# A GRU with block attention on one core: the last add in halves, gamma times cp placed by masked matmuls, the tokens' add moved

**Profiler page.** One profiled execution on the slowest core, in us unless ns is written; L12 is line 12 of the kernel. 1 busy time (PEld: TensorE's weight loads), 2 busy tenths in 40 slices (PEclk: granted clock), 3 DMA queues, 4 the chain that ended last, 5 costly groups with the idle time before them and its releaser, 6 DMA issues.

```text
span 371.8 us, 9814 instructions
## 1 busy us (share of the span) xinstructions
PE 361.5 (97%) x3272; PEld 212.2 (57%) x3272; DVE 266.2 (72%) x1142; ACT 157.6 (42%) x505; POOL 16.6 (4%) x49
## 2 busy tenths in 40 slices
PE   8998999999999999999999999999999999999895
PEld 5545655566665556665556666555666655444572
DVE  2937667677676778676768767676867676888787
ACT  4402325262534344352526263434445255865510
POOL 5013000000000000000000000000000000100100
PEclk9999999999999999999999999999999999999999
DMA  8995544424232322324142323232232412111138
GB/s 285 409 329 138 175 103 147 109 60 101 72 99 71 90 66 62 99 56 113 38 104 48 99 71 99 71 97 71 51 98 60 109 43 71 51 30 33 28 136 317
DMA packets 28101, 40.06 MB, mean 108 GB/s; under 512 B 3121, under 2 KB 19121, under 8 KB 28081
## 3 DMA queue, kind: packets, MB, share of 16 engines
q1 hardware_dynamic: 28080, 39.79, 36.7%
HBM read 19.60 MB, written 4.19 MB: 64 GB/s over the span
## 4 chain that ended last, share of the span: by engine, by line
PE 86%; DMA 5%; DVE 3%; issue 2%; SPq 1%; ACT 1%; POOLq 0%; DVEq 0%; POOL 0%
PE gates_ps L622 42%; PE gi_ps L591 36%; DMA gcx<-in_w_ih_dram 2%; DMA w_hh<-in_w_hh_dram 2%; PE gi_ps L604 1%; PE third_ps L622 1%; PE keys_ps L622 1%; PE fourth_ps L622 1%; SPq L276 1%; PE first_ps L761 1%; PE keys_ps L742 1%; DMA h_tok<-hist 1%; PE gi_ps L695 0%; PE small_ps L761 0%; POOLq L29 0%
## 5 line engine op out<-in xcount | busy, mean ns | idle before, releaser
L622 PE MATMUL gates_ps<-w_hh,turned 128*32 128x384 f32 x1920 | 167.2, 489 | 0.4 <-DVE turned L836 0.3
L622 PEld LDWEIGHTS gates_ps<-w_hh,turned 128*32 128x32 f32 x1920 | 56.4, 109 | 84.7 <-issue 56.0
L591 PE MATMUL gi_ps<-w_ih_hi,xt_hi 128*128 128x384 f32 x240 | 86.8, 363 | 0.0
L591 PE MATMUL gi_ps<-w_ih_hi,xt_lo 128*128 128x384 f32 x240 | 80.7, 338 | 0.0
L591 PE MATMUL gi_ps<-w_ih_lo,xt_hi 128*128 128x384 f32 x240 | 79.7, 334 | 0.0
L478 ACT ACTIVATE rz<-gates_ps 128x256 f32<-128x256 f32 x59 | 22.7, 385 | 128.7 <-PE gates_ps L622 128.7
L898 DVE TENSOR_TENSOR rz<-gates_ps,rz 128x128 f32<-128x128 f32 x59 | 17.2, 292 | 75.7 <-ACT rz L478 75.6
L591 PEld LDWEIGHTS gi_ps<-w_ih_hi,xt_hi 128*128 128x128 f32 x240 | 44.9, 187 | 37.5 <-issue 36.9
L591 PEld LDWEIGHTS gi_ps<-w_ih_lo,xt_hi 128*128 128x128 f32 x240 | 45.1, 188 | 0.0
L591 PEld LDWEIGHTS gi_ps<-w_ih_hi,xt_lo 128*128 128x128 f32 x240 | 44.9, 187 | 0.0
L836 DVE STREAM_TRANSPOSE turned<-hist 128x32 f32<-128x32 f32 x189 | 36.1, 216 | 2.1
(11 more groups left out here) (230 smaller groups left out, 298.1 us busy)
## 6 DMA issues: line engine op xcount, KB each, us to landing
gi<-gi_tok SPq DMA_DIRECT2D x60, 192.0 KB, 3.4
x1t<-in_x_t_dram SPq DMA_DIRECT2D x16, 256.0 KB, 3.3
gcx<-in_x_tok_dram SPq DMA_DIRECT2D x16, 256.0 KB, 3.2
h_tok<-hist SPq DMA_DIRECT2D x64, 64.0 KB, 2.2
out_dram<-gcx SPq DMA_DIRECT2D x16, 256.0 KB, 2.1
gcx<-in_w_ih_dram SPq DMA_DIRECT2D x4, 768.0 KB, 6.6
w_hh<-in_w_hh_dram SPq DMA_DIRECT2D x4, 768.0 KB, 9.4
wo_t<-in_wo_t_dram SPq DMA_DIRECT2D x1, 1024.0 KB, 5.4
```

The source lines that it names most:

```text
L591: mm = pe.matmul(gi_ps[tok][:, 0:G3], a[:, k, :], w[:, k, gi_cols(j)], start=(m == 0), stop=(m == 3 * NJ - 1))
L622: mm = pe.matmul(gates_bank(t)[j * B:(j + 1) * B, P:], before[:, k * B:(k + 1) * B], chunk(w_hh, k, j), start=False, stop=(k == NJ - 1), s ...
```

**Starting point.**

- median of 3 runs: 374.22 us (373.96 to 374.42)
- the profiled execution: 373.8 us
- its span in the profile: 371.8 us
- TensorE matmul, busy: 361.5 us, 97%
- VectorE, busy: 266.2 us, 72%
- ScalarE, busy: 157.6 us, 42%
- GpSimd, busy: 16.6 us, 4%
- the last state is turned (L1033): 342.43 us
- first cross sums on VectorE (L1151): 350.87 us
- first rstd laid (L752): 353.39 us
- fourth finish's wait for TensorE: 0.59 us, until 360.38 us
- last finish (L1181) starts: 368.59 us

**Computes.**

```python
def cell(h, x):
    gi = x @ W_ih + b_ih
    gh = h @ W_hh + b_hh
    r, z = sigmoid(i_r + h_r), sigmoid(i_z + h_z)
    n = tanh(i_n + r * h_n)
    return (1.0 - z) * n + z * h

block_repr = inputs.reshape(B, 8, 8, H).sum(axis=2)
keys = einsum('bnh,kh->bnk', block_repr, Wk)
keys = keys / sqrt(mean(keys * keys) + EPS) * rms_weight
attn = softmax(einsum('bnh,h->bn', keys, q))
attended = einsum('bn,bnh->bh', attn, block_repr)
x = inputs + (attended @ Wo.T)[:, None, :]
out = (x - mean(x)) / sqrt(var(x) + EPS) * ln_gamma + ln_beta
x = x + recurrent(x); x = x + out
```

**Patch.** x1's last add goes from one operation of VectorE, issued beside GpSimd's power, to two: half the columns after the power, the other half after the first cross part. Gamma times `cp` was made as a 128x512 product with a mask that GpSimd had prepared, and laid by one matmul; now it is one 128x128 product, placed by four matmuls whose weights are `same_b` times a column of `own_n`, which ScalarE makes. VectorE adds the last tokens after the second cross part and no longer ahead of the first cross sums; ScalarE's statistics of these tokens, their split and their centring move with it.

```diff
@@ vector engine
             dve.wait_ge(last_sums_ready, 1)
             dve.tensor_scalar(last_var, fourth_ps[:, 0:1], 1.0 / D, EPS, ALU.mult, ALU.add).then_inc(last_var_ready, 1)
+            def add_last_turned(first, end_):
+                tile = x1t[:, NQ - 1, first:end_, :].rearrange("p k (b t) -> p (k b) t", t=Q)
+                return dve.tensor_tensor(tile, tile, turned[:, Q:S, first * B:end_ * B].rearrange("p t c -> p c t"), ALU.add)
             dve.wait_ge(beta_added, NQ)
-            add_turned(NQ - 1, 1)
+            dve.wait_ge(last_rms_ready, 1)
+            add_last_turned(0, 2).then_inc(x1t_half_ready, 1)
             dve.wait_ge(last_weight_ready, 1)
...
             dve.transpose(cp_t, cp).then_inc(cp_t_ready, 1)
+            dve.tensor_tensor(cp_gamma, cp, gamma_rec, ALU.mult).then_inc(gcp_ready, 1)
...
-            dve.wait_ge(gmask_made, 1)
-            dve.tensor_tensor(gcp_own.rearrange("p (j u) -> p j u", j=NJ), gmask,
-                              cp[:, None, :].broadcast_to([P, NJ, P]), ALU.mult).then_inc(gcp_ready, 1)
...
-            add_tokens(NQ - 1)
             cross_own_sums(0)
...
             cross_part(0)
-            split_s2(NQ - Q, NQ)
+            add_last_turned(2, NJ).then_inc(x1t_ready, 1)
             inverse(0)
             spread_rstd(dve, 0)
             cross_own_sums(1)
             cross_part(1)
+            add_tokens(NQ - 1)
             inverse(1)
             spread_rstd(dve, 1)
             finish(0)
             finish(1)
+            split_s2(NQ - Q, NQ)
             finish(2)
...
             spread_rstd(dve, 2)
-            for quad in range(Q, 2 * Q):
-                finish(quad)
             centre_tokens(NQ - 1)
-            for quad in range(2 * Q, NQ):
+            for quad in range(Q, NQ):
                 finish(quad)
@@ scalar engine
+            for j in range(NJ):
+                act.activation(own_same[j], same_b[:], ACT.Copy, scale=own_n[:, j:j + 1]).then_inc(own_same_made, 1)
             act.wait_ge(last_dot_ready, 1)
...
-            token_stats(NQ - 1, stats_trash)
...
             keep_rstd(0)
             root(1)
+            token_stats(NQ - 1, stats_trash)
             act.wait_ge(s2_laid, 2)
@@ tensor engine
             pe.wait_ge(gcp_ready, 1)
-            pe.matmul(gates_ps[:], same_b[:], gcp_own, start=True, stop=True).then_inc(gcp_laid, 1)
+            pe.wait_ge(own_same_made, NJ)
+            for j in range(NJ):
+                mm = pe.matmul(gates_ps[:, j * P:(j + 1) * P], own_same[j], cp_gamma, start=True, stop=True,
+                               skip_group_check=True)
+            mm.then_inc(gcp_laid, 1)
...
             lay_s2(NQ - Q, Q, fourth_ps, 4 * Q)
+            pe.wait_ge(x1t_half_ready, 1)
             pe.wait_ge(x1t_ready, NQ)
             cross_sums(2, 3)
@@ gpsimd
-            pool.wait_ge(gi_tok_ready, T - Q)
-            pool.tensor_tensor(gmask, gamma_rec[:, None, :].broadcast_to([P, NJ, P]),
-                               own_n[:, :, None].broadcast_to([P, NJ, P]), ALU.mult).then_inc(gmask_made, 1)
```

More of the change, by code:

```diff
@@ L96, in gru_block_attention @@
         att_first, att_t, cp, cp_t, cp_sq, cp_beta = (end[:, c * P:(c + 1) * P] for c in range(6))
-        gcp_own, gcp_all, cross_own, rstd_of, stats_trash = (end[:, c * P:(c + 4) * P] for c in range(6, 26, 4))
+        gcp_all, cross_own, rstd_of, stats_trash = (end[:, c * P:(c + 4) * P] for c in range(10, 26, 4))
         cross, var, rstd, rstd_tok, s2c = (end[:, 26 * P + c * NQ:26 * P + (c + 1) * NQ] for c in range(5))
         keys_wq, b_of_tok, att_early, last_part = b_in[:, 0:D], b_in[:, D:D + P], b_in[:, D + P:D + 2 * P], b_in[:, D + 2 * P:D + 3 * P]
-        gmask = b_in[:, 2 * D:3 * D].rearrange("p (j u) -> p j u", j=NJ)
+        cp_gamma = b_in[:, 2 * D:2 * D + P]
+        own_same = [end[:, (28 + j) * P:(29 + j) * P] for j in range(NJ)]
         w_stage = gcx[:, 0:12, :].rearrange("p q n -> p (q n)").rearrange("p (k n) -> p k n", k=NJ)
@@ L126, in gru_block_attention @@
             sem("warmed"), sem("pe_warmed"), sem("bias_summed"), sem("first_laid"), sem("first_seeded"))
-        wq_ready, beta_turned, gmask_made, step_made = (
-            sem("wq_ready"), sem("beta_turned"), sem("gmask_made"), sem("step_made"))
+        wq_ready, beta_turned, own_same_made, step_made = (
+            sem("wq_ready"), sem("beta_turned"), sem("own_same_made"), sem("step_made"))
         w_hi_ready, w_lo_ready, b_in_ready = sem("w_hi_ready"), sem("w_lo_ready"), sem("b_in_ready")
@@ L136, in gru_block_attention @@
         x1t_ready, part_ready, beta_added = sem("x1t_ready"), sem("part_ready"), sem("beta_added")
+        x1t_half_ready = sem("x1t_half_ready")
         x1_ready, mean_ready, s2_ready, gcx_ready = sem("x1_ready"), sem("mean_ready"), sem("s2_ready"), sem("gcx_ready")
```

**Forecast.** Behind the recurrence's last step TensorE waits for a chain of small operations, and the last squares' laying sets the end. Of 1.6 us gained at the first rstd, 0.63 us lasts: 374.22 - 0.63 = 373.6 us, between 373.0 and 374.2.

**After the run.** Run time stayed within half a per cent, down by 0.22%.

The changed kernel took 373.64 us (373.0 to 374.34, 12 runs) against 374.53 us for the kernel before on the same occasions (373.91 to 375.15, 12 runs): a ratio of 0.9978, with an interval of 0.9968 to 0.9987. That is 0.5 to 1.2 us less.

What follows compares the result with a forecast made beforehand.

Steps and rivals of the forecast that it cites:

- GpSimd's power: On the chain to the last weight and cp: falls from 1.34 to 0.55 us once VectorE waits for it.
- `cp`: Centred projection behind GpSimd's power: it and the last weight come 0.79 us earlier.
- Part of the gain did not last: Between first rstd and last squares: of 1.6 us gained, only 0.63 us reaches the end.
- the first rstd: Laid by TensorE after the first cross sums: near 351.8 instead of 353.4 us.
- the tokens' add: On VectorE, now behind the second cross part: starts near 352.5, ends at 353.2 us; ScalarE's statistics start there.
- stand idle for almost 1 us: TensorE ahead of the last squares: idle for almost 1 us before they are laid.
- the last squares: Laid at L643, from where TensorE alone sets the end: near 355.13 instead of 355.76 us, 0.63 us gained.
- The last centring: On VectorE: fits into its 0.59 us of idle time before the fourth finish.
- the split: Ahead of the last squares: follows ScalarE's statistics by 1.68 us and starts near 354.9 us.
- A half-add: Half of x1's last add on VectorE: some 0.55 us, beside two ScalarE operations that cp waits for anyway.
- The four masked matmuls: 128x128 products on TensorE: cost about what the 512-wide one did, 1.1 us.
- The rival that was named: Power stays at 1.34 us whatever VectorE does: split 0.79 us later than reckoned, kernel 374.4 us; no separate chance given.

**Why the prediction was right, and where its sizes were off.**

The change was predicted to bring 0.63 us, from 374.22 to 373.6 us, within 373.0 to 374.2 us. It measured 373.64 us, with a ratio to the kernel before of 0.9978 (0.9968 to 0.9987). That the median lies so close to 373.6 us is partly luck: the forecast was reckoned from 374.22 us, the median of three runs of before, and 12 runs give 374.53 us. By the medians the gain is 0.89 us (0.5 to 1.2). By the traces it is 0.56 us, inside that interval: the stretch from the turning of the last state to the start of the last finish went from 26.16 to 25.60 us. A ratio of 0.22% was also the outcome held the less likely: faster by over 0.2% was given 0.41, within 0.2% was given 0.53.

**The main cause is GpSimd's power, which VectorE no longer holds up.** GpSimd raises one column to a power on the way to the last weight and the centred projection `cp`; before the change VectorE's last add to x1 was issued beside it. The power was predicted to fall from 1.34 to 0.55 us and to bring `cp` forward by 0.79 us; it fell to 0.55 us, and `cp` came 0.79 us earlier behind the last state. Putting x1's whole add back beside the power, with all the rest of the change kept, made the power 1.34 us again and the stretch 26.39 us: the gain was gone, and the kernel took 374.55 us against 374.5 us before. With the add in halves off the power alone, and nothing else changed, the stretch was 25.57 us and the ratio 0.9989 (0.998 to 0.9998). With half the add beside the power, the power took 0.86 us and the stretch 25.90 us. In the two cases with an add beside it the power ended 0.41 and 0.42 us behind the add's end, whether the add took 1.09 or 0.60 us. It is a wait for the add, not a slower power. VectorE being at work is not enough for it: in all six traces (before, the change and four variants of them) a reduction of 0.68 us, which has one input, started 0.16 or 0.17 us ahead of an earlier power, and that power took its 0.55 us and ended 0.03 or 0.04 us behind the reduction.

The Trainium skill, page "SBUF — State Buffer", section "SBUF: two separate sides", says that GpSimd and VectorE share one pair of ports that is locked for a whole instruction, and that a VectorE operation with two inputs in SBUF keeps a GpSimd operation which reads SBUF waiting if it comes first. By that rule this trace agrees where the add comes first: the add has both inputs in SBUF, started 0.16 us before the power and was waited for to its end. Where the power comes first the trace differs, and the measurement decides: an add of 128x128 with both inputs in SBUF started at 339.06 us, in the middle of a power that ran from 338.90 to 339.45 us, and took 0.29 us. That it is the ports which hold the power is not shown by a run of its own; the runs show the wait.

**Part of the gain did not last, as predicted, for the reason predicted.** TensorE lays the first rstd (the inverse roots of the first variances) and later the squares of the last tokens, which wait for VectorE's split of them, ScalarE's statistics and the tokens' add ahead of these. With the tokens' add behind the second cross part, the first rstd was expected 1.6 us earlier and came 1.65 us earlier; TensorE was then expected to stand idle for almost 1 us ahead of the last squares, and stood idle for 1.03 us. The last squares were expected 0.63 us earlier and came 0.56 us earlier. In all six traces the last finish follows them by 12.82 or 12.83 us, as the prediction had it: what moves them moves the end. With the tokens' add put back ahead of the first cross sums, and the halves and the masked matmuls (the four that place gamma times `cp`) kept, that idle time was gone, the stretch fell to 25.18 us and the kernel took 373.0 us. So the three parts of the change do not pull the same way: the halves bring 0.59 us alone; the masked matmuls, added to the halves, bring 25.57 - 25.18 = 0.39 us; the moved tokens' add takes back 25.60 - 25.18 = 0.42 us. These sizes hold beside the halves: without them the other two parts together cost 0.23 us. (The last centring stays ahead of the fourth finish in the kernel with the tokens' add put back; what it does alone was not tried.)

The last centring was expected to fit into VectorE's idle time before the fourth finish, and it did: the fourth finish starts 4.63 us behind the last squares after the change and 4.62 us behind them before.

**The sizes that were off.** The last squares came 0.07 us later than predicted, and so did the split that they wait for: 354.97 us where 354.9 us was predicted, once the 0.59 us by which the last state came later are taken off. The split follows the start of ScalarE's statistics by 1.67 us, where 1.68 us was predicted, so the 0.07 us came in ahead of them: the tokens' add was expected to end at 353.2 us and ended at 353.26 us, and the statistics started at 353.30 us. By the chain of waits the add follows TensorE's sum of `cp`'s squares, the masked matmuls and the second cross sums, so VectorE's shorter list does not set its start by itself. A half-add was taken as 0.55 us, half of 1.09 us; it measured 0.62 us. The second one stands in VectorE's list at 351.14 us and is not in that chain, so this difference is not shown to have delayed the squares. The four masked matmuls were taken as 1.1 us and took 1.14 us.

**The rival that was named**, that the power stays at 1.34 us whatever VectorE does, with 374.4 us, did not come true: the power took 0.55 us once VectorE waited. What such a power costs was seen rightly: with the whole add put back beside it, the changed kernel took 374.55 us.

**What to carry to other kernels.**

When a tiny operation of GpSimd lies on the chain, look at its length in other places of the same trace: if it is longer here than there (1.34 against 0.55 us), see what VectorE has in flight at its start, and let VectorE wait if its operation has slack. When work is moved behind a first result to bring that result forward, follow the moved work to the engine that needs it: here the first rstd gained 0.67 us and the last squares lost 0.42 us, and the end hung on the squares. Where the profiled executions of two versions already differ ahead of the change, measure both from the last common event.

**What the runs showed of the hardware that was not expected.**

The last state was turned anywhere from 342.43 to 343.40 us in the six traces, although the change touches almost nothing ahead of it: a spread of 0.97 us, more than the whole gain. The 22 runs of the kernel before alone spread over 1.44 us. In the kernel before, TensorE's first step of the recurrence already waits on the load of `w_hh` (0.80 us ahead of its last eight matmuls), and in the changed one 0.90 us. These last matmuls start at 22.47 and 23.05 us, which is 0.58 of the 0.59 us between these two traces. It does not explain all of the spread: from there to the last state the six traces show 319.96 to 320.82 us, and where the rest of it comes from stays open.

A VectorE operation does not always lengthen a power beside it. These lines are from the kernel before.

```profile
329.03 0.68 DVE L847 TENSOR_REDUCE parts_t<-x1t 128x128 f32<-128x512 f32 x1
329.20 0.55 POOL L376 TENSOR_TENSOR key_rms<-key_ss,half 128x1 f32<-128x1 f32 x1 [7.70 <-DVE key_ss L980]
...
338.75 0.28 DVE L987 TENSOR_TENSOR b_in<-b_in,turned 128x128 f32<-128x128 f32 x1
...
339.06 0.29 DVE L987 TENSOR_TENSOR b_in<-b_in,turned 128x128 f32<-128x128 f32 x1
```

The power of 329.20 us runs beside a reduction with one input and takes 0.55 us. Had it waited as it did for the adds, it would have ended some 0.41 us behind the reduction's end at 329.71 us; it ended 0.04 us behind it. Two adds of 128x128 started at 338.75 and 339.06 us, and the power of 338.90 us still took 0.55 us: it ended 0.42 us behind the end of the first add, and neither did it wait for the second nor the second for it.
